# A graph and mixture-of-experts kernel on one core: staging of stored rows, the order of POOL's work in the first FFN, the place of a zeroing, and the gate stage's products

## The chip, the cores and the metric

The kernel runs on one core of a Trainium2 chip. The metric is the device time of one execution in microseconds, the median of several runs.

## The reference, cut to what matters

Four blocks run over x, 6250 nodes of 256 values, with 100000 edges. `_layernorm` is a layer norm without scale and shift.

```python
x = x + mlp(concat[ln(x), mean of edge_attr over a node's edges, u[0]])        # 448 -> 512 -> 256
x = x + moe0(ln(x))      # one routing for all rows, 2 of 8 experts, GELU, then layer norm with gamma, beta
x = x + gcn(ln(x))       # h = ln(x) @ W; out[dst] += h[src] * dis[src] * dis[dst]
x = x + moe1(ln(x))      # top 1 of 8 experts per row by x @ gate_w + gate_b, capacity 977,
                         # y = (relu(x @ w1 + b1) @ w2 + b2) * probability; dropped rows get 0
```

## The kernel before, in words

Rows are handled in groups of two tiles of 125 (GT = 2, P = 125, G = 25 groups). Each engine has its own program, and semaphores order them. `in_turns` writes the first and last groups out and puts the rest into a loop. The stages follow each other, with overlap at the seams:

1. **Edge sums** (to about 1310 us). For 80 blocks of 10 x 125 edges ScalarE fills the place columns (`low_column`, L636 to L639), and POOL puts the rows into sorted order in DRAM (`put_rows`, L989), 10 indirect DMAs a block, four blocks in flight. TensorE and ScalarE compute the hidden term of x meanwhile (`hidden_x`), interleaved with `low_column`; that part begins after XH_AT blocks and needs the bias product L1926 on weights loaded after block 28. Then TensorE sums the sorted rows by node (`bucket_sums`, L1984).
2. **The first MLP** (1310 to 1480).
3. **The first FFN** (to about 1900), on values split into a high and a low part. For group g TensorE runs the transposes of group g-2 (L2067), the hidden products of group g+1 in four quarters (L2088 to L2090), and the output of group g (L2111 to L2113). ScalarE writes GELU (L794) and the high half h_hi (L787), POOL the low half h_lo (L1028). VectorE takes the output (L1538), a layer norm (L1406 to L1413, POOL's root L998, L1545 and on), adds to x, takes a second layer norm with a second root, and writes xh (L1559). POOL's order for group g is quoted here:

```python
root(s_vB, s_rB, g, ...)                  # first norm of group g-1
hidden0_lo(g + 1, 1 - s, range(4))        # four h_lo subtractions
root(s_v2, s_r2, g, ...)                  # second norm of group g-1
h_lo_part(g - 2)
```

4. **Messages** (1932 to 2585). dst is sorted in this data, so the branch `in_order_sums` is taken. VectorE sets one-hot selections (`select_edges`, L1598 to L1606), TensorE multiplies (L2143, L2152) and sums windows of gathered rows (L2133), POOL gathers rows (L1064) whose indices ScalarE copies (`sources`, L831). The sums lie in `big`, which a memset (L1686) sets to zero before the branch. VectorE then waits for the kept ends to come back (s_back).
5. **Adding and gate** (2586 to 2720). TensorE transposes the sums, VectorE adds them to x (L1650). SP stores each group of x twice as soon as it is added: to `x3_rows` (L594), from which the experts gather, and to `out` (L595). For the gate, VectorE takes mean and variance (L1720 to L1725), copies the mean into `row3`, POOL writes the root into `row3` (L998), VectorE writes xh (L1709), TensorE transposes (L2212), ScalarE copies (L894), TensorE multiplies with the gate weights (L2222) into one bank for all 50 tiles. One addition of the bias follows (L1733), then softmax, ranks and slots (to L1810). SP writes `row3` (mean, root, probability) as three columns of `x3_rows` (L600) and loads the experts' weights (L610).
6. **The experts** (from 2741). POOL gathers rows (L1120), TensorE multiplies (L2257 and on), POOL scatters into `out`.

Of the kernel before, what the change touches and what calls it, by code (L numbers as in the profile page):

```python
# [5 lines left out]
P = 125  # L6
# [42 lines left out]
XH_AT = 30  # L49
# [60 lines left out]
def build(nc, a, out):  # L110
# [3 lines left out]
    with ctx:  # L114
# [221 lines left out]
        row3 = xg_area[:, 16 * T:(16 + XW - D) * T].rearrange("p (t c) -> p t c", t=T)  # L336
# [9 lines left out]
        prob = row3[:, :, PROB - D]  # L346
# [66 lines left out]
        s_v3, s_r3, s_x3, s_t3, s_t3e, s_l3, s_l3e = sem("ln3_var"), sem("ln3_rstd"), sem("ln3_rows"), sem("ln3_T_in_psum"), sem("ln3_T_in_sbuf"), sem("gate_in_psum"), sem("gate_in_sbuf")  # L413
# [43 lines left out]
        def _(sp):  # L457
# [124 lines left out]
            with sp.Else():  # L582
                sp.wait_ge(s_branch, 1)
# [12 lines left out]

            in_turns(sp, steps, store_x3, G, 2, 3, 2)
            sp.wait_ge(s_gate, 2)
            with nc.allow_non_contiguous_dma(reason="three columns of the experts' rows"):
                sp.dma_start(x3_v[:, :, D:XW], row3).then_inc(s_prob, 16)  # L600


            def load_expert(e, s=None):
                s = e % 2 if s is None else s
                if isinstance(e, int) and e < 2:
                    if e == 0:
                        sp.wait_ge(s_gate, 4)
# [15 lines left out]
        def _(act):  # L623
# [319 lines left out]
            for i in range(2):  # L943
                act.wait_ge(s_rows[i], 16 * ((G + 1 - i) // 2))
# [10 lines left out]
        def _(pool):  # L955
# [139 lines left out]
            def gate_roots(g, s=None):  # L1095
                s = g % 2 if s is None else s
                root(s_v3, s_r3, g + 1, row3[:, bass.ds(g * GT, GT), 1:2].rearrange("p t a -> p (t a)"), var[:, s, :])
# [56 lines left out]
        def _(dve):  # L1154
# [465 lines left out]
            def in_order_sums():  # L1620
                v.tensor_copy(near[:, 0:2 * P], iota_f[:, :]).then_inc(s_tabs, sorted_.up())
# [13 lines left out]
                settle(sorted_)  # L1635
                for r in range(len(RANGES)):
# [49 lines left out]
            v.memset(big[:, 0:2 * NB], 0.0).then_inc(s_dve, st.up())  # L1686
            settle()
# [15 lines left out]
            def ln3_rows(g, s):  # L1703
# [3 lines left out]
                for t in range(GT):  # L1707
                    n = bass.ds(g * GT + t, 1)
                    i_ = v.tensor_scalar(xh[:, s, t, :], x[:, n, :].rearrange("p a d -> p (a d)"),  # L1709
                                         mv[:, s, t, 0:1], row3[:, n, 1:2].rearrange("p a c -> p (a c)"),  # L1710
                                         ALU.subtract, ALU.mult)
                i_.then_inc(s_x3, 1)

            def gate_group(g, s=None):
                fixed = isinstance(g, int)
                s = g % 2 if s is None else s
                settle()
                dve.nop(nofuse=True)
                for t in range(GT):
                    v.bn_stats(stat[:, s, t, :], x[:, bass.ds(g * GT + t, 1), :].rearrange("p a d -> p (a d)")).then_inc(s_dve, st.up())  # L1720
                settle_fixed()
                for t in range(GT):
                    v.bn_aggr(mv[:, s, t, :], stat[:, s, t, :]).then_inc(s_dve, st.up())
                settle()
                v.tensor_scalar(var[:, s, :], mv[:, s, :, 1:2].rearrange("p t a -> p (t a)"), EPS, None, ALU.add).then_inc(s_v3, 1)  # L1725
# [591 lines left out]
```

## Time and profile before

| | |
|---|---|
| median of 3 runs | 3175.92 us (3170.86 to 3181.34) |
| the profiled execution's own time | 3175.92 us |
| its span | 3174.1 us |
| busy: TensorE, VectorE, ScalarE, POOL | 2284.6, 2044.1, 863.4, 2067.8 us |
| granted TensorE clock, mean | 0.826 |
| bytes moved | 358.6 MB, 113 GB/s over the span |

The shares say little, as each stage has a limit of its own. The profile lists instructions by engine and line of the kernel, with what ended the idle time ahead of them in brackets. PE is TensorE, DVE VectorE, ACT ScalarE, POOL GpSimd, and SPq the queue of SyncE.

### The profile page before, as it was taken

Reading aid. Unit: us, or ns where it says so; the run is one execution under the profiler, and the core shown is the slowest. Engines: PE = TensorE matmul, PEld = TensorE weight load, DVE = VectorE, ACT = ScalarE, POOL = GpSimd, SP = SyncE. Lnnn points to the kernel's source line nnn. Section 1 sums busy time; section 2 is a strip of 40 time slices with the busy share of each in tenths; the row PEclk is TensorE's granted clock in tenths of the full one; section 3 lists DMA queues with packets and bytes.
Section 4 is the critical chain, followed back from the end, with each engine's and each line's share of the span. In section 5 each row is a group of like instructions: output and inputs, shape, how many; then the busy total and the mean of one; then the engine's idle time right before and its main releaser. Section 6 shows DMA issues by size and latency. Waiting matters only on the chain.

```text
span 3174.1 us, 49123 instructions
## 1 busy us (share of the span) xinstructions
PE 2284.6 (72%) x14349; PEld 2096.1 (66%) x14350; DVE 2044.1 (64%) x3305; ACT 863.4 (27%) x2246; POOL 2067.8 (65%) x1707
## 2 busy tenths in 40 slices
PE   0000047779899995997889984777887877798997
PEld 0000036668888885775889873666676767798997
DVE  8889976732323332465788876765665567488987
ACT  0000012210000000132545442344454421354543
POOL 5777877777777775010555545567788742488886
PEclk9999998865555555698999996899999895699999
DMA  6543345455444452122011114566777753423231
GB/s 202 151 115 94 81 124 152 146 163 123 114 114 117 113 136 71 50 77 66 20 49 51 51 61 139 140 165 187 193 197 190 192 146 112 86 63 84 63 90 33
DMA packets 341517, 358.60 MB, mean 113 GB/s; under 512 B 209280, under 2 KB 248560, under 8 KB 341125
## 3 DMA queue, kind: packets, MB, share of 16 engines
q1 hardware_dynamic: 209538, 196.84, 21.3%
q0 software_dynamic: 105984, 93.52, 13.0%
q10 hardware_dynamic: 25853, 66.46, 6.8%
q8 instruction: 75, 1.23, 0.2%
q14 instruction: 67, 0.55, 0.1%
HBM read 234.90 MB, written 122.85 MB: 113 GB/s over the span
## 4 chain that ended last, share of the span: by engine, by line
PE 35%; POOL 25%; issue 15%; DVE 13%; DMA 4%; DVEq 4%; SPq 4%; ACT 1%; another core or an unknown queue 0%; POOLq 0%; ACTq 0%
POOL sorted L989 18%; PE ps L1984 13%; PE ps L2133 4%; POOL h_lo L1028 3%; PE ps L2033 3%; PE ps L2152 3%; PE ps L2143 3%; DVEq L1596 2%; DVE hT L1606 2%; DVE yb L1874 2%; PE ps L2011 2%; POOL rstd L998 1%; SPq L595 1%; SPq L594 1%; DMA big<-x_rows,idx_a 1%
## 5 line engine op out<-in xcount | busy, mean ns | idle before, releaser
L1064 POOL DMA_INDIRECT mid<-h_rows,idx_a x400 | 485.5, 1214 | 172.5 <-issue 113.7
L1984 PE MATMUL ps<-big 128*128 128x65 f32 x2380 | 528.6, 419 | 87.5 <-issue 49.7
L1984 PEld LDWEIGHTS ps<-big 128*128 128x128 f32 x2380 | 514.0, 331 | 103.2 <-issue 102.4
L1361 DVE COPY mid<-big 128x28 f32 (+1 forms) x85 | 22.6, 266 | 448.2 <-PE ps L1984 306.8
L998 POOL TENSOR_TENSOR rstd<-var,neg_half 125x2 f32<-125x2 f32 (+1 forms) x75 | 63.2, 843 | 373.1 <-DVE var L1413 373.0
L989 POOL DMA_INDIRECT sorted<-yb,idx_a x200 | 239.6, 1198 | 83.9 <-issue 60.5
L989 POOL DMA_INDIRECT sorted<-wk,idx_a x200 | 238.1, 1191 | 60.9 <-issue 60.9
L989 POOL DMA_INDIRECT sorted<-xh,idx_b x200 | 237.9, 1190 | 60.9 <-issue 60.6
L989 POOL DMA_INDIRECT sorted<-mid,idx_b x200 | 237.9, 1190 | 60.9 <-issue 60.3
L2152 PE MATMUL ps<-adj,h_in_r 128*128 128x304 f32 (+3 forms) x980 | 244.2, 376 | 38.3 <-issue 36.1
L1606 DVE TENSOR_TENSOR hT<-ps,mid 128x608 bf16<-128x608 f32 (+3 forms) x245 | 255.1, 1041 | 0.1
L1897 PE MATMUL ps<-ones,ends 125*49 125x1 f32 x16 | 2.6, 230 | 343.5 <-DVE ends L1214 343.5
L2143 PE MATMUL ps<-hT,mid 128*128 128x288 bf16 (+3 forms) x637 | 146.2, 335 | 130.7 <-DVE hT L1606 108.7
L1897 PEld LDWEIGHTS ps<-ones,ends 125*49 125x49 f32 x16 | 1.9, 177 | 347.2 <-DVE ends L1214 332.0
L2133 PEld LDWEIGHTS ps<-mid 125*128 125x128 f32 x1600 | 218.8, 217 | 2.3 <-issue 1.5
L2152 PEld LDWEIGHTS ps<-adj,h_in_r 128*128 128x128 f32 x980 | 173.8, 212 | 68.6 <-issue 53.1
L2133 PE MATMUL ps<-mid 125*128 125x96 f32 x1600 | 216.9, 298 | 1.2 <-issue 1.2
L847 ACT ACTIVATE adj<-ps 128x304 fp32r<-128x304 f32 (+3 forms) x245 | 111.1, 457 | 373.4 <-PE ps L2143 276.3
L1598 DVE TENSOR_TENSOR mid<-hT,mid 128x2 f32<-128x2 f32 (+3 forms) x294 | 45.8, 161 | 217.0 <-PE ps L2143 107.5
L1107 POOL TENSOR_TENSOR h_lo<-x,h_hi 128x500 fp32r<-128x500 f32 x128 | 166.3, 1328 | 24.8 <-ACT h_hi L913 22.4
L1028 POOL TENSOR_TENSOR h_lo<-ends,h_hi 128x500 fp32r<-128x500 f32 x100 | 142.4, 1440 | 50.5 <-ACT h_hi L787 48.1
L1362 DVE TENSOR_TENSOR big<-ps,big 128x1792 f32<-128x1792 f32 x85 | 171.5, 2018 | 0.0
(333 smaller groups left out, 6534.4 us busy)
## 6 DMA issues: line engine op xcount, KB each, us to landing
h_in_r<-h_parts SPq DMA_DIRECT2D x245, 256.0 KB
big<-sorted ACTq DMA_DIRECT2D x85, 469.0 KB
sorted<-hT SPq DMA_DIRECT2D x73, 469.0 KB
mid<-in_L_ffn_w SPq DMA_DIRECT2D x16, 1024.0 KB
hid_x<-hT ACTq DMA_DIRECT2D x25, 500.0 KB
mid<-hid_x SPq DMA_DIRECT2D x25, 500.0 KB
h_parts<-h_part_r SPq DMA_DIRECT2D x25, 500.0 KB
mid<-h_rows,idx_a POOLq DMA_INDIRECT x400
```

Of the source, the lines that this page charges most:

```text
L847: act.activation(adj[:, s, 0:w], ps[:, 2 + s, 0:w], ACT.Copy).then_inc(s_adje, 1)
L989: nc.gpsimd.indirect_dma_start(sorted_rows[c], bass.IndirectOffsetOnAxis(to_row[k][:, i:i + 1], 0), va[k][:, i, :], None).then_inc(s_put[k ...
L1028: nc.gpsimd.tensor_tensor(h0_lo[:, s, m, :], h0_whole[:, s, m, :], h_hi[:, s, m, :].bitcast(f32), ALU.subtract).then_inc(s_hBlo, 1)
L1064: nc.gpsimd.indirect_dma_start(mg4[:, s, i, :], None, h_rows, bass.IndirectOffsetOnAxis(idx4[:, s, i:i + 1], 0)).then_inc(s_gk[s], 16)
L1107: nc.gpsimd.tensor_tensor(h_lo[:, s, m, :], h_whole[:, m, :], h_hi[:, s, m, :].bitcast(f32), ALU.subtract).then_inc(s_hlo, 1)
L1362: v.tensor_tensor(node_hot[:, s % 2], lo_near.unsqueeze(1).to_broadcast([BR, GA, BR]), rows2[:, s, :, CW:CW + 1].to_broadcast([BR, GA, BR] ...
L1606: v.tensor_tensor(dst_sel[:, s, 0:n * w].rearrange("p (k w) -> p k w", w=w), near[:, 0:w].unsqueeze(1).to_broadcast([BR, n, w]), dst_rel[: ...
L1984: i_ = mm(banks[:, bass.ds(o_, CW)], node_hot[:, s % 2, i, :], rows2[:, s, i, 0:CW], start=False, stop=True, skip_group_check=True)
L2033: i_ = mm(ps[0:P, 4 + s, t * D:(t + 1) * D], hT[:, s, m, t * P:(t + 1) * P], wA2[:, m, :], start=(m == 0), stop=(m == 3))
L2133: i_ = mm(ps[:, 4 + s, c * WN:(c + 1) * WN], mg4[:, slot, i, c * 128:(c + 1) * 128], onto[:, slot, i, :], start=(i == 0), stop=(i == HW - 1))
L2143: i_ = mm(ps[:, 2 + s, 0:w], node_sel[:, s, k, :], dst_sel[:, s, k * w:(k + 1) * w], start=(k == 0), stop=(k == n - 1))
L2152: i_ = mm(ps[:, c, 0:w], h_in_r[:, slot, k, c * 128:(c + 1) * 128], adj[:, s, 0:w], start=(first and k == 0), stop=(last and k == 1))
```

## The change

It has five parts.

- XH_AT goes from 30 to 28: the hidden term of x begins two blocks earlier on ScalarE. The 16 blocks interleaved with it stay 16.
- In the first FFN, POOL does h_lo of quarters 0 and 1 of group g+1 ahead of the first root, and quarters 2 and 3 after it.
- The zeroing of `big` moves from ahead of the wait for s_back to the start of `in_order_sums`, behind it. The wait for its end stands ahead of the first selection.
- ScalarE copies x, mean and root of each group into one of two staging buffers in `mid`; SP stores 258 columns of `x3_rows` from there, after it stored x to `out`. The first of these stores now waits for the group's variance instead of the addition. The probabilities follow as one column. The waits for all these stores move from ScalarE to SP, ahead of the experts' weights.
- The gate products of a group go to bank 6 or 7 by turns, and VectorE adds the bias for each group, three groups later. The root is written to `rstd`, and the copies of the mean go.

```diff
-XH_AT = 30
+XH_AT = 28
...
+        stage = mid[0:P, 0:2 * GT * XW].rearrange("p (s t d) -> p s t d", s=2, t=GT)
...
             def store_x3(g, s=None):
                 n = bass.ds(g * GT, GT)
-                sp.wait_ge(s_upd, UPD + g + 1)
-                sp.dma_start(x3_v[:, n, 0:D], x[:, n, :]).then_inc(s_rows[s], 16)
+                sp.wait_ge(s_v3, g + 1)
                 sp.dma_start(out_v[:, n, :], x[:, n, :]).then_inc(s_base, 16)
+                sp.wait_ge(s_x3c, g + 1)
+                sp.dma_start(x3_v[:, n, 0:PROB], stage[:, s, :, 0:PROB]).then_inc(s_rows[s], 16)
...
-                sp.dma_start(x3_v[:, :, D:XW], row3).then_inc(s_prob, 16)
+                sp.dma_start(x3_v[:, :, PROB:XW], prob.unsqueeze(2)).then_inc(s_prob, 16)
...
             def gate_copy(g, s=None):
+                act.wait_ge(s_r3, g + 1)
+                n = bass.ds(g * GT, GT)
+                if not (isinstance(g, int) and g < 2):
+                    act.wait_ge(s_rows[s], uses(g, s, 16) - 16)
+                act.activation(stage[:, s, :, 0:D], x[:, n, :], ACT.Copy)
+                act.activation(stage[:, s, :, MEAN:MEAN + 1], mv[:, s, :, 0:1], ACT.Copy)
+                act.activation(stage[:, s, :, RSTD:RSTD + 1], rstd[:, s, :].unsqueeze(2), ACT.Copy).then_inc(s_x3c, 1)
                 act.wait_ge(s_t3, g + 1)
...
             def ffn0(g, s=None):            # POOL
+                if not (fixed and g == G - 1):
+                    hidden0_lo(g + 1, 1 - s, (0, 1))
                 if not (fixed and g == 0):
                     root(s_vB, s_rB, g, rstd[:, 1 - s, :], var[:, 1 - s, :])
                 if not (fixed and g == G - 1):
-                    hidden0_lo(g + 1, 1 - s, range(4))
+                    hidden0_lo(g + 1, 1 - s, (2, 3))
...
             def in_order_sums():            # VectorE
+                v.memset(big[:, 0:2 * NB], 0.0).then_inc(s_branch, 1)
                 v.tensor_copy(near[:, 0:2 * P], iota_f[:, :]).then_inc(s_tabs, sorted_.up())
...
                 settle(sorted_)
+                dve.wait_ge(s_branch, 1)
                 for r in range(len(RANGES)):
                     select_edges(r, 0, r * TB, 0)
...
-            v.memset(big[:, 0:2 * NB], 0.0).then_inc(s_dve, st.up())
-            settle()
             dve.wait_ge(s_back, 64)
...
+            def logits(g, s):
+                dve.wait_ge(s_l3, g + 1)
+                v.tensor_tensor(gate3[:, 0, bass.ds(g * GT, GT), :], ps[0:P, 6 + s, 0:GT * E].rearrange("p (t e) -> p t e", t=GT),
+                                gb[:, :].unsqueeze(1).to_broadcast([P, GT, E]), ALU.add).then_inc(s_l3e, 1)
```

## Rows read from the trace of the kernel before

**Rows 1.** Busy time by stretch: from:to, length, engines (instructions), clock, DMA share, GB/s

```profile
1540.00:1880.00 340.00, 308.45 (x2379) 300.02 (x2378) 283.65 (x487) 173.37 (x394) 194.20 (x155) 0.97 0.15 48
2160.00:2560.00 400.00, 322.64 (x2035) 272.38 (x2035) 234.34 (x545) 183.38 (x534) 319.23 (x264) 0.91 0.72 192
2612.00:2674.00 62.00, 58.19 (x288) 57.80 (x289) 48.10 (x199) 14.56 (x25) 18.53 (x25) 0.51 0.34 112
```

**Rows 2.** Waits of POOL from 0 to 1240 us: total, times, longest

```profile
POOL sorted L989 <- ACT idx_b L639: 24.0, 3, 23.4
```

**Rows 3.** Timeline of the edge sums: start, length, engine, line, operation [idle before <-releaser]

```profile
426.60 1.65 PE L1926 MATMUL ps<-u,mid 128*128 128x1 f32 x7 [9.71 <-DMA mid<-in_L_gnn_W]
...
456.70 1.19 POOL L989 DMA_INDIRECT sorted<-yb,idx_a  x1 [0.30 <-issue]
...
1241.37 6.23 PE L1984 MATMUL ps<-big 128*128 128x65 f32 x28 [27.70 <-DVE big L1362]
```

**Rows 4.** Timeline of VectorE in the first FFN

```profile
1555.21 1.67 DVE L1559 TENSOR_SCALAR xh<-x,mv,rstd 125x256 f32<-125x256 f32 x2 [0.81 <-POOL rstd L998]
...
1710.31 1.71 DVE L1559 TENSOR_SCALAR xh<-x,mv,rstd 125x256 f32 x2 [1.89 <-POOL rstd L998]
...
1716.95 1.77 DVE L1545 TENSOR_SCALAR wk<-yb,mv,rstd 125x256 f32<-125x256 f32 x2 [0.59 <-POOL rstd L998]
...
1725.08 0.17 DVE L1413 TENSOR_SCALAR var<-mv 125x2 f32<-125x2 f32 x1
1726.15 1.57 DVE L1559 TENSOR_SCALAR xh<-x,mv,rstd 125x256 f32 x2 [0.90 <-POOL rstd L998]
```

**Rows 5.** Timeline of ScalarE, second quarter of h_hi in the same turn

```profile
1717.99 0.62 ACT L787 ACTIVATE h_hi<-ends 128x500 fp32r<-128x500 f32 x1
```

**Rows 6.** POOL's timeline, both roots of that turn; last, all h_lo (min/median/max ns)

```profile
1715.70 1.22 POOL L998 TENSOR_TENSOR rstd<-var,neg_half 125x2 f32<-125x2 f32 x1 [4.16 <-DVE var L1413]
...
1725.32 0.70 POOL L998 TENSOR_TENSOR rstd<-var,neg_half 125x2 f32<-125x2 f32 x1 [2.04 <-DVE var L1413]
...
L1028 POOL TENSOR_TENSOR h_lo<-ends,h_hi x100: 1241/1276/1730, 1516.7 to 1875.9; 128x500 fp32r<-128x500 f32 x100
```

**Rows 7.** Timeline of VectorE in the tail of that stage, no h_lo beside it

```profile
1883.89 0.74 DVE L1545 TENSOR_SCALAR wk<-yb,mv,rstd 125x256 f32<-125x256 f32 x2 [0.81 <-POOL rstd L998]
...
1888.05 0.17 DVE L1413 TENSOR_SCALAR var<-mv 125x2 f32<-125x2 f32 x1
```

**Rows 8.** Chain of waits in a slow stretch of TensorE, first and last of 17, and after

```profile
1698.41 0.15 PE ps L2088
...
1700.26 0.21 PE ps L2088
...
1701.76 0.19 PE ps L2089
1701.94 0.12 PE ps L2090
```

**Rows 9.** VectorE around the wait for s_back, and waits of POOL from 1940 to 2160 us

```profile
1903.60 10.69 DVE L1686 MEMSET big<- 128x12756 f32 x1 [2.61 <-issue]
1932.37 0.42 DVE L1621 COPY ps<-lo_iota 128x250 f32<-128x250 f32 x1 [18.08 <-issue]
...
POOL mid L1064 <- ACT idx_a L831: 40.9, 16, 3.9
```

**Rows 10.** Timeline from the first store to the experts' first product

```profile
2587.51 0.34 SPq L594 DMA_DIRECT2D x_rows<-x  x1
...
2612.42 0.17 DVE L1725 TENSOR_SCALAR var<-mv 125x2 f32<-125x2 f32 x1
...
2673.55 0.59 ACT L894 ACTIVATE xTg<-ps 128x500 f32<-128x500 f32 x1 [1.82 <-PE ps L2212]
...
2676.72 0.57 DVE L1733 TENSOR_TENSOR mid<-ps,gb 125x400 f32<-125x400 f32 x1 [7.18 <-PE ps L2222]
...
2697.39 2.08 SPq L595 DMA_DIRECT2D out<-x  x1
...
2702.03 18.34 SPq L610 DMA_DIRECT2D mid<-in_L_ffn_w  x1
...
2720.19 0.17 DVE L1810 COPY idx_a<-wk 125x8 uint32<-125x8 uint32 x1
...
2741.51 0.55 PE L2257 MATMUL ps<-xT_hi,w_hi 128*128 128x250 f32 x1 [0.64 <-DVE xT_lo L1821]
```

More of the change, by code:

```diff
@@ L334, in build @@
         tab = mid[0:P, 0:2 * K * GT * D].rearrange("p (s k t d) -> p s k t d", s=2, k=K, t=GT)
-        row3 = xg_area[:, 16 * T:(16 + XW - D) * T].rearrange("p (t c) -> p t c", t=T)
+        stage = mid[0:P, 0:2 * GT * XW].rearrange("p (s t d) -> p s t d", s=2, t=GT)
         lo_hot, o = cut(big, P, 0, 2 * EB * P)
@@ L345, in build @@
         g50 = xg[:, :, :, :].rearrange("p s t d -> p (s t d)")[:, 0:16 * T].rearrange("p (k t) -> p k t", k=16)
-        prob = row3[:, :, PROB - D]
+        prob = g50[:, 13, :]
         tile_end = g50[:, 14, 0:E]
@@ L592, in store_x3 @@
                 n = bass.ds(g * GT, GT)
-                sp.wait_ge(s_upd, UPD + g + 1)
-                sp.dma_start(x3_v[:, n, 0:D], x[:, n, :]).then_inc(s_rows[s], 16)
+                sp.wait_ge(s_v3, g + 1)
                 sp.dma_start(out_v[:, n, :], x[:, n, :]).then_inc(s_base, 16)
+                sp.wait_ge(s_x3c, g + 1)
+                sp.dma_start(x3_v[:, n, 0:PROB], stage[:, s, :, 0:PROB]).then_inc(s_rows[s], 16)
             in_turns(sp, steps, store_x3, G, 2, 3, 2)
             sp.wait_ge(s_gate, 2)
-            with nc.allow_non_contiguous_dma(reason="three columns of the experts' rows"):
-                sp.dma_start(x3_v[:, :, D:XW], row3).then_inc(s_prob, 16)
+            with nc.allow_non_contiguous_dma(reason="a column of the experts' rows"):
+                sp.dma_start(x3_v[:, :, PROB:XW], prob.unsqueeze(2)).then_inc(s_prob, 16)
             def load_expert(e, s=None):
@@ L606, in load_expert @@
                     if e == 0:
+                        for i in range(2):
+                            sp.wait_ge(s_rows[i], 16 * ((G + 1 - i) // 2))
                         sp.wait_ge(s_gate, 4)
@@ L942, in _ @@
             act.wait_ge(s_base, 16 * G)
-            for i in range(2):
-                act.wait_ge(s_rows[i], 16 * ((G + 1 - i) // 2))
             act.wait_ge(s_wE[0], 64)
@@ L1096, in gate_roots @@
                 s = g % 2 if s is None else s
-                root(s_v3, s_r3, g + 1, row3[:, bass.ds(g * GT, GT), 1:2].rearrange("p t a -> p (t a)"), var[:, s, :])
+                root(s_v3, s_r3, g + 1, rstd[:, s, :], var[:, s, :])
             in_turns(pool, steps, gate_roots, G, 2, 3, 2)
@@ L1716, in gate_group @@
                 s = g % 2 if s is None else s
+                if not (fixed and g < 2):
+                    dve.wait_ge(s_x3c, g - 1)
                 settle()
[L1718 to L1725, printed above, removed]
-                v.tensor_copy(row3[:, bass.ds(g * GT, GT), 0:1], mv[:, s, :, 0:1]).then_inc(s_dve, st.up())
+                ln_stats(lambda t: x[:, bass.ds(g * GT + t, 1), :].rearrange("p a d -> p (a d)"), s, stat, mv, var, s_v3,
+                         None if fixed and g < 3 else lambda: logits(g - 3, 1 - s))
                 if not (fixed and g == 0):
@@ L1731, in _ @@
             ln3_rows(G - 1, (G - 1) % 2)
-            dve.wait_ge(s_l3, G)
-            v.tensor_tensor(gate3[:, 0], ps[0:P, 6, 0:T * E].rearrange("p (t e) -> p t e", t=T),
-                            gb[:, :].unsqueeze(1).to_broadcast([P, T, E]), ALU.add).then_inc(s_l3e, 1)
-            dve.wait_ge(s_l3e, 1)
+            for g in (G - 3, G - 2, G - 1):
+                logits(g, g % 2)
+            dve.wait_ge(s_l3e, G)
             def tt(o_, i0, i1, op):
@@ L2213, in T3, with gate_mm @@
                 i_.then_inc(s_t3, 1)
-            def gate_mm(g):
-                s = g % 2
-                if g < G - 1:
+            def gate_mm(g, s=None):
+                s = g % 2 if s is None else s
+                if not (isinstance(g, int) and g == G - 1):
                     T3(g + 1, 1 - s)
                 pe.wait_ge(s_t3e, g + 1)
+                if not (isinstance(g, int) and g < 2):
+                    pe.wait_ge(s_l3e, g - 1)
                 for t in range(GT):
                     for c in range(2):
-                        i_ = mm(ps[0:P, 6, (g * GT + t) * E:(g * GT + t + 1) * E], xTg[:, s, c, t * P:(t + 1) * P], gw[:, c, :], start=(c == 0), stop=(c == 1))
+                        i_ = mm(ps[0:P, 6 + s, t * E:(t + 1) * E], xTg[:, s, c, t * P:(t + 1) * P], gw[:, c, :], start=(c == 0), stop=(c == 1))
                 i_.then_inc(s_l3, 1)
             T3(0, 0)
-            for g in range(G):
-                gate_mm(g)
+            in_turns(pe, steps, gate_mm, G, 2, 3, 2)
             pe.wait_ge(s_gate, 3)
```

9 lines of the change are left out of this document (3 added, 6 removed).

## The prediction

> **What bounds the kernel now.** I read the kernel stage by stage, since the change touches five places that are far apart. The table by stretch comes first [rows 1]. The reader is to see there that the engine that limits is another one in each stage. Then I read, for each place the change touches, who waits there for whom.
>
> In the first 1240 us POOL puts rows without a break. It waits 24 us for ScalarE in all, nearly all of it in one wait, and apart from that only the 0.3 us of issue between two puts [rows 2, 3]. TensorE, which sums the sorted rows, has run out of them before the end: it sits idle 27.7 us before its last chunk [rows 3]. So POOL sets the end of this stage.
>
> In the stage of the first FFN (1540 to 1880) TensorE is busy 91%, but it does not set the pace [rows 1]. The pace is a loop of VectorE and POOL: xh (L1559), the next group's variance (L1413), POOL's root (L998), the normalising (L1545 and on), a second variance, a second root, xh again. One turn takes (1727.72 - 1556.88) / 11 = 15.53 us, from the ends of the L1559 rows [rows 4].
>
> In the message stage (1940 to 2585) POOL is busy 80% from 2160 on, which is the share it has in a row of puts without a break (1.19 us and 0.3 of issue), so it is at its limit there. Between 1940 and 2160 it waits 40.9 us for ScalarE [rows 1, 3, 9]. In the gate stage the SP queue stores all rows of x twice from 2587.5 to 2699.5, at a flat 112 GB/s and 34% of the DMA engines [rows 1, 10].
>
> **Part 1: XH_AT 30 to 28.** The hidden term of x starts two blocks (2 x 14.9 us) earlier on ScalarE, and TensorE's bucket sums with it. POOL's puts stay as they are as long as ScalarE delivers. The bias product it now waits for (L1926) starts at 426.6, and POOL needs block 28 at 456.7, after 28 us [rows 3]. TensorE's idle time before the last chunk only grows from 27.7 to some 58 us. Cost 0. If TensorE were the bound, this would give up to 30 us; that is a rival below.
>
> **Part 2: POOL's order in the first FFN.** Two of the four subtractions h_lo of group g+1 move ahead of the root of group g-1. POOL is idle 4.16 us before that root [rows 6], which looks like room. But the data are not there in that time. The second quarter of h_hi is written from 1717.99 to 1718.61, while the root ran at 1715.70 [rows 5, 6]. And those quarters can't come earlier, because TensorE makes the hidden group g+1 only after the transposes of group g-2, and these wait for xh of g-2. So the loop becomes: xh, transposes, three quarters of the hidden product, h_hi, two h_lo, root, VectorE, xh. Everything in it is serial.
>
> The new turn, laid on the turn that starts when L1559 ends at 1712.02: h_hi of quarter 1 ends at 1718.61; one h_lo is 1.28 us (the median) [rows 6] and ends at 1719.95; the root is 0.70 (it took 1.22 where x_lo ran beside it, which is past by then) and ends at 1720.67. L1545 starts at 1720.7 instead of 1716.95: +3.75 us.
>
> Something comes back. From the start of L1545 to the end of the second L1413 VectorE took 8.30 us with four h_lo beside it, and 4.33 us in the tail of the stage where none ran [rows 4, 7]. So each h_lo costs VectorE 0.99 us. With two left after the root it is 4.33 + 1.98 = 6.31 us, a gain of 1.99. The turn becomes 15.70 + 3.75 - 1.99 = 17.46 us, 1.93 above the mean of 15.53.
>
> The Trainium skill (SBUF — State Buffer, on the shared port pair) says that a VectorE operation with two SBUF inputs and a GpSimd operation that reads SBUF exclude each other for a whole instruction. The trace agrees in kind with 0.99 us for a h_lo of 1.28; by the rule the gain of the two moved ones would be up to 2.56 us and the turn 16.9 us.
>
> To this comes the clock. TensorE has about 308.45 / 340 x 15.53 = 14.1 us of work per turn, which would be 81% of it. The stretch nearest to that, busy 80.7%, has a granted clock of 0.91, against 0.97 in this stage now [rows 1]. So 18% of the time, 3.1 us per turn, would be at the lower of the two levels; a product takes 0.21 us there and 0.12 above [rows 8], so some 1.3 us are lost. Of the 14.1 us of work about 5.2 (transposes and three quarters) lie in the new loop, so 0.5 us counts if the slow stretches fall evenly. The one in the rows came right after a pause, and the pause now ends where the loop enters TensorE, so I take 1.0. The bounds are 0 and 1.6, which is that whole slow stretch (17 products, 0.09 us each) inside the loop.
>
> The loop has 23 such turns (POOL's groups 1 to 23). 23 x (1.93 + 1.0) = +67 us; bounds 23 x 1.93 = 44 and 23 x 3.53 = 81.
>
> **Part 3: the zeroing of the sums.** It takes 10.69 us and runs now at 1903.60, in VectorE's wait for the kept ends, which ends at 1932 [rows 9]. It moves behind that wait, ahead of every table and of the first selection. Nothing covers it there. TensorE's first product waits for the selection, ScalarE's index copies are queued behind TensorE's products, and POOL's gathers wait for them (the 40.9 us). POOL has no slack to take it back, as it is at its limit after 2160. +10.7 us; lower bound 5, if POOL's first blocks, which do not depend on VectorE, absorb part of it.
>
> **Part 4: the stores and the gate stage.** Now x is stored as soon as each group's sum is added, from 2587.5. After, the store to out waits for the variance of its group (the first L1725 is at 2612.42), and that to x3_rows for a staging copy on ScalarE besides. Both are still 250 rows of 1 KB per group. The queue moves no faster: 50 stores in 112 us, flat while TensorE and VectorE do quite different things. Started at 2612.6, they are issued by about 2725 instead of 2699.5: +25.
>
> The Trainium skill (DMA: Bandwidth & Descriptors, how many engines) says that a copy from SP is spread over the largest number of engines up to 16 that divides the slowest dimension, which is 5 for 125 partitions. The trace agrees: 34% of 16 engines is 5.4. By that rule the engines in use are full, and no order of issue gains on them.
>
> Besides, the gate stage is now tied to the stores: there are two staging buffers, and ScalarE's copy of group g waits until that of g-2 is written. Queued behind that wait on ScalarE are its transpose copies, on which TensorE and the logits depend, and VectorE waits for the copies in turn; behind SP's new waits stand only the later stores and the experts' loads. So each group takes two stores, 4.56 us, instead of the 2.4 us (0.59 + 1.82) that a group takes on ScalarE's row now [rows 10]. The store of group 22 (the 46th) lands at about 2614.5 + 46 x 2.28 = 2719.4. ScalarE's copies of group 24 (an estimated 1.1 us for the three, by the 0.59 of L894 for 500 elements), its transpose copy (0.6) and the gate products (an estimated 1.7) follow, so the softmax starts at 2723.4 instead of 2676.7: +46.7. The chain to the slot indices is unchanged, 2720.2 becomes 2766.9, and POOL's gathers start then. Four of them at 1.5 us (1.19 and 0.3, as the puts of rows 3), an estimated 3 us to land, and 1.5 us on VectorE put the first product of the experts at 2777.4, instead of 2741.5, where the weights were the last to arrive [rows 10]. So 10.8 of the 46.7 us are hidden behind what the weights' wait was; their own loads leave the queue behind the probabilities' column, as now, some 20 us after the stores, and are in about 13 us later, near 2761. +36 us. Bounds: 25, the stores' shift alone, and 50, if rows of 1032 bytes take longer or if the hidden part stays exposed. The moved logits, the copies into row3 that go, and the root that is written elsewhere lie inside the 4.56 us and cost nothing; without that cover they would be below 25 x 0.2 us.
>
> **Sum.** 67 + 10.7 + 36 = +114 us on the profiled execution's 3175.9 us (its span of 3174.1 and 1.8 around it), which is also the median of the runs: 3290 us. A measurement of this kernel tells 0.3%, some 10 us, from no change.
>
> **Rivals.**
> (a) The two h_lo do find their data in POOL's idle time. Then each turn saves 1.99 us of VectorE's delay and 0.52 of the root, 23 x 2.51 = 58 us, against 47 for parts 3 and 4: 3165 us, faster. It decides when the second quarter of h_hi ends more than 2.6 us before the root can start, and the trace has it 2.9 us after that. Chance 0.05: 0.03 faster, and 0.02 the same, where more than 36 us go in part 4.
> (b) The reordering changes nothing, as TensorE (91% busy) is the true bound and takes up the slack. For it speaks that share; against it that VectorE starts L1559 and L1545 right after a root each time, and works without a pause between [rows 4]. 3176 + 47 = 3223 us. Chance 0.08.
> (c) The stores are hidden, because the queue is limited by issue and runs ahead once the two kinds alternate differently: part 4 costs 0 to 10, 3255 to 3264 us. Against it stand the flat 112 GB/s. Chance 0.1.
> (d) TensorE's start two blocks earlier shortens the first stage by 30 us: 3260 us. Against it the 27.7 us of idle time. Chance 0.03.
> (e) The clock falls to the lower level in every turn and also outside the three quarters, or the stores get slower: above 3330 us. Chance 0.1.
> The forecast, 3245 to 3330 around 3290, has 0.64, and (c) and (d) end inside this range, which so holds 0.77. It takes in the sums of the bounds, 44 + 5 + 25 = 74 (3250 us) and 81 + 11 + 50 = 142 (3318 us). Faster 0.03, same 0.02, slower 0.95.
>
> **What would show it.** Right: L1559 comes every 18 to 19 us, with h_hi (L787) the releaser of h_lo ahead of the root; a memset of 10.7 us right after 1932 plus the shift, and the first selection behind it; stores at the same 112 GB/s from the first variance on, gate groups every 4.5 us. Wrong: turns of 15.5 us or less, stores above 130 GB/s, or a first stage that ends before 1300. I would be most wrong through the clock term, which is the only one without a row of its own.

## The result, and the profile after

| | before | after |
|---|---|---|
| median, 4 runs each on the same chip | 3176.46 us | 3277.19 us |
| ratio | | 1.0326, 95% interval 1.0309 to 1.0344 |
| profiled execution, its span | 3175.9, 3174.1 us | 3274.2, 3272.4 us |
| granted TensorE clock, mean | 0.826 | 0.825 |

The changed kernel is slower by 101 us in the medians and by 98.3 us in the two spans. The forecast was 3290 us, 13 us more than the median. All five places can be read in the trace. The line numbers of the changed kernel are a little higher: xh is L1568, POOL's root L1005, h_lo L1035.

First the table by stretch: from:to, length, busy time of PE, PEld, DVE, ACT and POOL, then granted clock, share of the DMA engines and GB/s. It answers to [rows 1].

```profile
1540.00:1880.00 340.00, 273.35 (x2092) 265.19 (x2093) 221.48 (x435) 153.00 (x348) 145.15 (x134) 0.96 0.13 42
2160.00:2560.00 400.00, 319.71 (x2044) 268.40 (x2044) 238.96 (x553) 184.09 (x534) 316.23 (x262) 0.94 0.71 192
2690.00:2770.00 80.00, 44.43 (x207) 42.89 (x208) 33.05 (x137) 21.91 (x68) 13.43 (x18) 0.50 0.34 112
```

In the first FFN every engine does less per microsecond: the loop got longer, and nobody is the bound. POOL in the message stage is as full as before. In the gate stage the stores move at 112 GB/s and 34%, exactly as before, but TensorE is busy 56% of it, where it was 94%.

Next the edge sums, TensorE's last wait and its last chunk, against [rows 3].

```profile
1239.64 6.23 PE L1990 MATMUL ps<-big 128*128 128x65 f32 x28 [34.50 <-DVE big L1371]
...
1292.64 6.23 PE L1990 MATMUL ps<-big 128*128 128x65 f32 x28 [0.49 <-issue]
```

The same wait was 27.70 us at 1241.37 before, so these rows begin 1.7 us earlier. It is the last wait for the sorted rows and not the last piece of work: eight more groups of 28 products follow, before and after. TensorE's idle time that ends with the sorted rows (releaser L1362, now L1371) grew from 37.5 to 64.4 us in all: the earlier start of TensorE became waiting, as forecast. But it is spread over five waits, and the longest is 34.50 us, where the prediction had some 58.

The loop of the first FFN, one turn of VectorE and POOL, against [rows 4 to 6].

```profile
1699.45 1.66 DVE L1568 TENSOR_SCALAR xh<-x,mv,rstd 125x256 f32 x2 [0.81 <-POOL rstd L1005]
...
1706.08 2.63 POOL L1035 TENSOR_TENSOR h_lo<-ends,h_hi 128x500 fp32r<-128x500 f32 x2 [5.43 <-ACT h_hi L789]
1708.66 0.70 POOL L1005 TENSOR_TENSOR rstd<-var,neg_half 125x2 f32<-125x2 f32 x1
1709.32 2.55 POOL L1035 TENSOR_TENSOR h_lo<-ends,h_hi 128x500 fp32r<-128x500 f32 x2
...
1709.39 2.63 DVE L1554 TENSOR_SCALAR wk<-yb,mv,rstd 125x256 f32<-125x256 f32 x2 [3.94 <-POOL rstd L1005]
1712.06 0.69 DVE L1556 TENSOR_TENSOR wk<-wk,gamma 125x512 f32<-125x512 f32 x1
...
1715.44 0.17 DVE L1422 TENSOR_SCALAR var<-mv 125x2 f32<-125x2 f32 x1
1716.51 1.57 DVE L1568 TENSOR_SCALAR xh<-x,mv,rstd 125x256 f32 x2 [0.90 <-POOL rstd L1005]
```

POOL waits 5.43 us for h_hi, does two h_lo, and only then the root, and VectorE has been idle for 3.94 us when it comes. The turn is 1716.51 - 1699.45 = 17.06 us. The two h_lo that are left behind the root delay the two VectorE operations of L1554 (2.63 us together instead of 0.74), and the next ones run free (0.69).

Two turns of the stage are longer. Below stand the starts of xh around them and the last xh of the stage, then a hidden product early and late in the first of these turns.

```profile
1610.52 1.57 DVE L1568 TENSOR_SCALAR xh<-x,mv,rstd 125x256 f32 x2 [0.90 <-POOL rstd L1005]
1629.92 1.67 DVE L1568 TENSOR_SCALAR xh<-x,mv,rstd 125x256 f32 x2 [0.81 <-POOL rstd L1005]
1648.35 1.58 DVE L1568 TENSOR_SCALAR xh<-x,mv,rstd 125x256 f32 x2 [0.90 <-POOL rstd L1005]
...
1946.98 0.74 DVE L1568 TENSOR_SCALAR xh<-x,mv,rstd 125x256 f32<-125x256 f32 x2 [0.81 <-POOL rstd L1005]
```

```profile
1613.76 0.41 PE L2094 MATMUL ps<-xB_hi,wB_hi 128*128 128x250 f32 x1
...
1617.94 0.28 PE L2094 MATMUL ps<-xB_hi,wB_hi 128*128 128x250 f32 x1
```

These turns take 19.40 and 18.43 us, and the slow products (0.41 instead of 0.28) lie at their beginning, right in the loop. The same pair comes once more, from 1818.79 on. The last xh started at 1900.26 before, so it is 46.7 us later.

The zeroing, against [rows 9].

```profile
1981.71 10.69 DVE L1630 MEMSET big<- 128x12756 f32 x1 [33.99 <-issue]
1992.31 0.40 DVE L1631 COPY ps<-lo_iota 128x250 f32<-128x250 f32 x1
...
1997.50 0.16 DVE L1607 TENSOR_TENSOR mid<-hT,mid 128x2 f32<-128x2 f32 x1 [0.79 <-DVE mid L1644]
...
2668.75 0.17 DVE L1422 TENSOR_SCALAR var<-mv 125x2 f32<-125x2 f32 x1
```

The first table copy comes 45.3 us after the last xh, where it was 32.1 us: 13.2 us more, of which 10.7 are the zeroing and 2.5 a later start for which the trace names no releaser. POOL's first gathers do not depend on it (1980.16, also 46.7 us later than before), but it waits 68.8 us for ScalarE instead of 58.9 in what follows. The first variance of the gate stage is at 2668.75 instead of 2612.42: 56.3 us, which is 46.7 and another 9.6. One pair of traces does not fix these 9.6 closely: with no change in the message stage, the two kernels with late h_lo and the one with one quarter, all shown below, have 2.7 to 8.5 us more than the kernel before from the last xh to the first variance.

The gate stage. The chain of waits in its middle (start, length, what):

```profile
2734.75 8.24 DMA x_rows<-mid
2742.99 0.02 issue
...
2743.96 0.04 SPq L595
2744.00 0.04 issue
...
2744.11 8.25 DMA x_rows<-mid
```

One of two buffers is free only when its store has landed, 8.24 us after the issue. With 1.1 us more until the next store of that buffer is issued, which holds the copies, this makes 9.36 us per two groups, 4.68 a group. The timeline of ScalarE and, further on, of the end of the stage, against [rows 10]:

```profile
2743.11 0.63 ACT L899 ACTIVATE mid<-x 125x512 f32 x1 [3.40 <-DMA x_rows<-mid]
...
2747.80 0.63 ACT L899 ACTIVATE mid<-x 125x512 f32 x1 [3.39 <-DMA x_rows<-mid]
```

```profile
2783.49 0.17 DVE L1723 TENSOR_TENSOR mid<-ps,gb 125x16 f32<-125x16 f32 x1 [4.30 <-PE ps L2230]
...
2826.53 0.17 DVE L1816 COPY idx_a<-wk 125x8 uint32<-125x8 uint32 x1
2826.61 4.62 DVE L1822 TENSOR_TENSOR w_lo<-mid,w_hi 128x1024 fp32r<-128x1024 f32 x4
2827.78 2.35 POOL L1129 DMA_INDIRECT big<-x_rows,idx_a  x1 [53.62 <-issue]
...
2840.02 0.56 PE L2264 MATMUL ps<-xT_hi,w_hi 128*128 128x250 f32 x1
```

From the first variance to the experts' first product it is 171.3 us, and was 129.1: 42.2 us more. So the spans split into 46.7 for the first FFN (with the 1.7 us gained ahead of it inside), 9.6 for the zeroing and 42.2 for the gate stage, 98.5 together, where the spans differ by 98.3; behind the first product of the experts nothing is lost or won.

### The profile page after: what moved, and what is told of

Its sections match the earlier page's. It is cut to its first block, busy times and chain, and to the rows that moved or that the text cites. A ratio compares the mean times of both kernels' runs of the same rounds, so it can differ in the third digit from the quotient of the medians.

```text
span 3272.4 us, 49254 instructions
## 1 busy us (share of the span) xinstructions
PE 2268.7 (69%) x14349; PEld 2076.5 (63%) x14350; DVE 2012.1 (61%) x3304; ACT 880.7 (27%) x2321; POOL 2037.9 (62%) x1707
## 4 chain that ended last, share of the span: by engine, by line
POOL 32%; PE 26%; issue 16%; DVE 13%; DMA 7%; DVEq 3%; ACT 2%; another core or an unknown queue 0%; SPq 0%; POOLq 0%; ACTq 0%
POOL sorted L996 27%; PE ps L2139 4%; DMA x_rows<-mid 3%; PE ps L2158 3%; PE ps L2039 3%; PE ps L2149 3%; DVEq L1605 2%; POOL h_lo L1035 2%; DVE hT L1615 2%; PE ps L1990 2%; DVE yb L1880 2%; PE ps L2017 2%; PE ps L2094 1%; PE ps L2096 1%; PE ps L2095 1%
## 5 line engine op out<-in xcount | busy, mean ns | idle before, releaser
L1990 PE MATMUL ps<-big 128*128 128x65 f32 x2380 | 528.5, 419 | 116.4 <-DVE big L1371 64.4
L1005 POOL TENSOR_TENSOR rstd<-var,neg_half 125x2 f32<-125x2 f32 (+1 forms) x100 | 71.5, 715 | 452.6 <-DVE var L1422 452.6
L1035 POOL TENSOR_TENSOR h_lo<-ends,h_hi 128x500 fp32r<-128x500 f32 x100 | 127.1, 1283 | 169.9 <-ACT h_hi L789 167.5
L1607 DVE TENSOR_TENSOR mid<-hT,mid 128x2 f32<-128x2 f32 (+3 forms) x294 | 45.7, 161 | 212.6 <-PE ps L2149 122.8
L2149 PEld LDWEIGHTS ps<-hT,mid 128*128 128x128 bf16 x637 | 52.6, 106 | 189.8 <-DVE hT L1615 139.5
```

Source lines behind the costliest of these rows:

```text
L1005: nc.gpsimd.tensor_tensor(out_, in_, neg_half[:, 0:in_.shape[1]], ALU.pow).then_inc(done, 1)
L1035: nc.gpsimd.tensor_tensor(h0_lo[:, s, m, :], h0_whole[:, s, m, :], h_hi[:, s, m, :].bitcast(f32), ALU.subtract).then_inc(s_hBlo, 1)
L1990: i_ = mm(banks[:, bass.ds(o_, CW)], node_hot[:, s % 2, i, :], rows2[:, s, i, 0:CW], start=False, stop=True, skip_group_check=True)
L2149: i_ = mm(ps[:, 2 + s, 0:w], node_sel[:, s, k, :], dst_sel[:, s, k * w:(k + 1) * w], start=(k == 0), stop=(k == n - 1))
```

## The experiments

Twelve kernels were run, in three sets of four; each ratio is to the kernel before on the same chip in the same set. The three sets ran the kernel before in 3251, 3181 and 3261 us, on other chips than the one with 3176, so only ratios, and lengths inside one stage, are compared over sets; "us" behind a ratio is that ratio less one, times 3176.

### One part at a time

**POOL's order alone**

```diff
+                if not (fixed and g == G - 1):
+                    hidden0_lo(g + 1, 1 - s, (0, 1))
                 if not (fixed and g == 0):
                     root(s_vB, s_rB, g, rstd[:, 1 - s, :], var[:, 1 - s, :])
                 if not (fixed and g == G - 1):
-                    hidden0_lo(g + 1, 1 - s, range(4))
+                    hidden0_lo(g + 1, 1 - s, (2, 3))
```

> Kernel before with only POOL's new order in the first FFN. My theory (all of the turn is one serial loop, xh, transposes, hidden, h_hi, two h_lo, root, VectorE): the turn becomes 17.07 us in most turns, as in the trace of the changed kernel, instead of 15.53; the last xh (L1559) starts 45 to 50 us later than 1900.26, and the time is 3176 + 48 = 3224 us, ratio 1.015. Rival (a), the two h_lo find POOL's idle time: 3176 - 58 = 3118 us. Rival (b), TensorE is the bound and takes up the slack: 3176 us. Rival of the clock as I sized it, 1.0 us a turn more: 3243 us.

Measured 1.0146 (1.0117 to 1.0175), +46 us; turns of 17.07 us, and three pairs of slow turns instead of two, at other places (the first is 19.74 and 18.45 us, from 1592.05 on). The serial loop stands, both rivals fall, and so does the clock term at 1.0 us a turn.

**The zeroing alone**, with the waits that go with it; the move itself:

```diff
             def in_order_sums():
+                v.memset(big[:, 0:2 * NB], 0.0).then_inc(s_branch, 1)
...
-            v.memset(big[:, 0:2 * NB], 0.0).then_inc(s_dve, st.up())
```

> Kernel before with only the zeroing moved behind the wait for the kept ends. Theory: 10.7 us of VectorE with nothing beside it, and POOL at its limit later in the message stage: first selection 10.7 us later and 3187 us, ratio 1.0034. Rival: POOL's first blocks absorb a part, 3181 us or less, ratio 1.0016. Rival: the zeroing is free there, 3176 us.

Measured 1.0027 (1.0010 to 1.0043), +9 us (3 to 14). It costs something; the interval does not tell 10.7 from 5. From the last xh to the first variance of the gate stage its trace has 772.9 us; the other three of this set, where the zeroing is as before, have 756.1, 762.4 and 762.9, which is 10 to 17 us less.

**The stores and the gate stage alone**, all edits of part 4, of which these are two:

```diff
-                sp.dma_start(x3_v[:, n, 0:D], x[:, n, :]).then_inc(s_rows[s], 16)
+                sp.dma_start(x3_v[:, n, 0:PROB], stage[:, s, :, 0:PROB]).then_inc(s_rows[s], 16)
...
+                act.activation(stage[:, s, :, 0:D], x[:, n, :], ACT.Copy)
...
```

> Kernel before with only part 4 (stores on the variance, staging buffers, gate products by group). Theory: the staged groups pass at 4.67 us each, softmax starts some 50 us later than 2677.3, of which about 10 were hidden behind the weights' wait: 3176 + 42 = 3218 us, ratio 1.013. Rival as I predicted it: +36, 3212 us. Rival (c), the stores are hidden: 3176 to 3186 us.

Measured 1.0119 (1.0092 to 1.0147), +38 us (29 to 47). From first variance to first product it is 171.34 us, as in the whole change (171.27). Rival (c) falls.

**XH_AT alone**

```diff
-XH_AT = 30
+XH_AT = 28
```

> Kernel before with only XH_AT 28 instead of 30. Theory: POOL's row of puts sets the end of the edge sums, and TensorE's idle time before its last chunk grows from 27.7 to some 58 us: 3176 us, ratio 1.000 (between 0.999 and 1.001). Rival (d), TensorE's start sets it: 3146 us, ratio 0.991.

Measured 1.0014 (0.9997 to 1.0030): no gain, and no difference that this tells. TensorE's idle time on those rows is 69.1 us in its trace, and POOL's last put of the edge sums starts at 1260.64, with the zeroing alone on the same chip at 1260.61. The four parts add up to 46 + 9 + 38 + 4 = 97 us, for 101 to 103 measured together.

### The loop of the first FFN

Four kernels move h_lo to other places, the rest is as before. A number in brackets is the quarter.

**One quarter ahead of the root**

```diff
+                    hidden0_lo(g + 1, 1 - s, (0,))
                     root(s_vB, ...)
-                    hidden0_lo(g + 1, 1 - s, range(4))
+                    hidden0_lo(g + 1, 1 - s, (1, 2, 3))
```

> Kernel before, with h_lo of quarter 0 alone ahead of the first root, quarters 1 to 3 behind it. If the loop is serial through h_hi: quarter 0 of h_hi ends some 1.4 us before quarter 1, and one h_lo fewer stands ahead of the root. The root then starts at about L1559's end + 5.2 (h_hi 0) + 1.3 = 6.5 us instead of 3.7 (before) and 8 (changed kernel): a turn of 15.53 + 2.8 - 1.0 (one h_lo fewer beside VectorE) = 17.3 us less what is saved in the shorter first root, some 16.5, and the first FFN 20 to 30 us longer: 3196 to 3206 us, about half of what two quarters cost. Rival: the loss comes from TensorE waiting for h_lo or from the clock, not from the root's delay; then one quarter costs nothing, 3176 us.

Measured 1.0225 (1.0208 to 1.0243), +71 us: more than with two quarters, not half of it. Where the clock stays up, xh comes 16.55 us after xh, as expected; but most turns take 18.1 or 19.4 us. TensorE's timeline in such a turn:

```profile
1706.33 1.10 PE L2069 MATMUL ps<-ident,xh 125*128 125x125 f32 x4 [2.83 <-DVE xh L1561]
...
1707.86 0.41 PE L2090 MATMUL ps<-xB_hi,wB_hi 128*128 128x250 f32 x1
...
1713.11 0.28 PE L2090 MATMUL ps<-xB_hi,wB_hi 128*128 128x250 f32 x1
```

Its granted clock is 0.50, the lower level, from 1706.0 to 1712.0 and 1.00 from 1714.0 to 1726.0. So the slow stretch begins at the end of the pause and lies whole in the loop: h_hi of quarter 0 ends 9.3 us after xh starts, and 6.6 us in the changed kernel.

**Three quarters ahead of the root**

```diff
+                    hidden0_lo(g + 1, 1 - s, (0, 1, 2))
                     root(s_vB, ...)
-                    hidden0_lo(g + 1, 1 - s, range(4))
+                    hidden0_lo(g + 1, 1 - s, (3,))
```

> Kernel before, with h_lo of quarters 0 to 2 ahead of the first root and only quarter 3 behind it. The serial loop without the clock: the third quarter of h_hi comes 1.4 us after the second, one h_lo fewer lies beside VectorE (-1.0): 17.07 + 0.4 = 17.5 us a turn, 23 x 2.0 = 45 us, 3221 us, ratio 1.014. If the clock does what it did with one quarter ahead (granted 0.88, turns of 18.1 and 19.4 us instead of 16.5, 2 us more each): ratio 1.029. That tells whether a longer pause of TensorE costs more clock, or whether it depends on the pattern.

Measured 1.0282 (1.0262 to 1.0301), +90 us, with turns of 18 to 20 us: again with the clock's loss. The stretch 1640 to 1880 of the changed kernel, of one quarter, and of three:

```profile
1640.00:1880.00 240.00, 192.71 (x1497) 186.81 (x1496) 159.24 (x308) 108.59 (x248) 104.50 (x97) 0.98 0.13 43
```

```profile
1640.00:1880.00 240.00, 201.83 (x1407) 196.24 (x1406) 159.97 (x286) 102.80 (x235) 99.08 (x92) 0.88 0.13 42
```

```profile
1640.00:1880.00 240.00, 193.71 (x1347) 188.32 (x1346) 126.44 (x266) 100.40 (x229) 96.92 (x89) 0.88 0.12 39
```

TensorE is busy 80%, 84% and 81%, and the clock is 0.98, 0.88 and 0.88. The first and the third have the same busy share and differ in clock. So the share of busy time does not foretell it (and a lower clock makes the same products longer, which is in the share), nor does the number of quarters (one and three fall in most turns, two in a few), nor the pause alone: nearly every turn of the changed kernel has a pause of 3.3 to 3.5 us ahead of its transposes, and the clock falls in four; with one quarter the pauses are 2.8 to 3.0 us, and it falls in most. What decides it stays open.

**Two quarters behind the second root, and all four**

```diff
                     root(s_vB, ...)
-                    hidden0_lo(g + 1, 1 - s, range(4))
+                    hidden0_lo(g + 1, 1 - s, (0, 1))
                     root(s_v2, ...)
+                    hidden0_lo(g + 1, 1 - s, (2, 3))
```

In the second of the two kernels nothing stands between the roots, and range(4) behind them.

> Kernel before, with h_lo of quarters 0 and 1 between the roots and 2 and 3 behind the second root. Theory (VectorE's loop with POOL sets the turn, and h_lo beside it costs VectorE 1.0 us each): between the first root and xh two h_lo fewer lie beside VectorE, so the turn is 2.0 us shorter, 15.53 to 13.5, where TensorE's 14.1 us of work a turn becomes the bound: 14.1 to 14.5 us a turn, 23 x 1.0 to 1.4 = 23 to 33 us faster, 3143 to 3153 us. Rival: the late h_lo lie beside xh and the next transposes and only move the contention: 3176 us. Rival: TensorE's output of the next group waits for them: slower.

> Kernel before, with all four h_lo behind the second root. Theory: no h_lo beside the two norms, VectorE's part is 4.33 instead of 8.30 us, so by the loop alone the turn would be 11.6 us; TensorE's 14.1 us bound it: 14.1 to 14.5, 3143 to 3153 us, if TensorE's output of group g+1 does not wait for the late h_lo. Rival: the four h_lo (5.1 us) now end after TensorE needs them, or hold up the next first root: the gain is less than with two late, or a loss.

Measured 1.0020 (1.0005 to 1.0036) and 1.0020 (1.0008 to 1.0033): no gain, 6 us lost. The turn stays 15.5 us. VectorE and POOL with all four late:

```profile
1716.99 0.74 DVE L1545 TENSOR_SCALAR wk<-yb,mv,rstd 125x256 f32<-125x256 f32 x2 [0.59 <-POOL rstd L998]
...
1721.15 0.17 DVE L1413 TENSOR_SCALAR var<-mv 125x2 f32<-125x2 f32 x1
1722.22 2.49 DVE L1559 TENSOR_SCALAR xh<-x,mv,rstd 125x256 f32 x2 [0.91 <-POOL rstd L998]
1724.64 2.61 DVE L1531 TENSOR_SCALAR wk<-x,mv,rstd 125x256 f32 x2
```

```profile
1722.07 5.03 POOL L1028 TENSOR_TENSOR h_lo<-ends,h_hi 128x500 fp32r<-128x500 f32 x4
```

From L1545 to the second variance VectorE now takes 4.33 us, as in the tail [rows 7], instead of 8.30. But the h_lo block xh (2.49 instead of 1.57) and the two operations behind it (L1531 2.61 instead of 0.72, L1535 1.66 instead of 0.69). The delay is moved, not removed; in either place VectorE loses about 1 us a h_lo. The Trainium skill (SBUF — State Buffer, "SBUF: two separate sides") says that the pair of ports is held for a whole instruction and the loser fully blocks; the trace agrees in kind, as L1531 takes 2.61 instead of 0.72 us beside two h_lo.

### The gate stage

**Eight staging buffers in the changed kernel**

```diff
-        stage = mid[0:P, 0:2 * GT * XW].rearrange("p (s t d) -> p s t d", s=2, t=GT)
+        stage = mid[0:P, 0:8 * GT * XW].rearrange("p (s t d) -> p s t d", s=8, t=GT)
...
             def gate_copy(g, b=None):
...
-                    act.wait_ge(s_rows[s], uses(g, s, 16) - 16)
+                    act.wait_ge(s_rows[b], g * 2 - b * 2)
```

Each buffer has a semaphore of its own; six are those of the branch for unsorted data, which does not run here.

> Changed kernel with eight staging buffers instead of two, all else as in it. Theory (the two buffers tie ScalarE's copies, and behind them the gate products, to the landing of the stores): the copies run eight groups ahead of the landings instead of two, so the softmax starts 6 x 4.6 = 28 us sooner after the first store; the stores themselves move at the same 112 GB/s and end when they did; the experts' first product then waits for the weights behind the stores, so that 12 to 20 us are gained: 3257 to 3265 us. Rival 1: the landing of 8.2 us, not the bandwidth, sets 4.67 us a group, and more in flight makes the stores faster: a pace of 2 to 4 us a group, stores done 15 us or more sooner, 3245 us or less. Rival 2: the gate stage is not tied to the stores: 3277 us.

Measured 1.0278 (1.0261 to 1.0295), that is 15 us less than the whole change (the two intervals allow 4 to 26). From first variance to first product it is 163.9 us, 7.4 less. ScalarE waits no more for stores, and the stores are no faster (the last is 119 us after the first), so rival 1 falls. But the softmax starts only 13.7 us sooner after the first variance, not 28: a group still takes 3.9 us (first to last variance 93.4 us over 24), where it was 2.2 before the change. Something else holds the stage. Nor do all of the 13.7 us reach the experts, as the end of the stage shows (SP, VectorE, ScalarE):

```profile
2807.65 11.73 SPq L612 DMA_DIRECT2D mid<-in_L_ffn_w  x1
...
2822.18 0.17 DVE L1817 COPY idx_a<-wk 125x8 uint32<-125x8 uint32 x1
...
2833.01 3.90 ACT L912 ACTIVATE w_hi<-mid 128x1024 fp32r<-128x1024 f32 x4 [51.92 <-DMA b2E<-in_L_ffn_b]
```

The weights are loaded behind the last stores and are in 10.8 us after the slot indices. The first product comes 19.8 us after these, where it is 13.5 in the changed kernel. So 6.3 us go to the weights, and the gate chain alone would have come out near 157.5 us.

**The gate products and the bias by groups, alone**

```diff
+            def logits(g, s):
+                dve.wait_ge(s_l3, g + 1)
+                v.tensor_tensor(gate3[:, 0, bass.ds(g * GT, GT), :], ps[0:P, 6 + s, 0:GT * E]...
...
+                ln_stats(..., s, stat, mv, var, s_v3, None if fixed and g < 3 else lambda: logits(g - 3, 1 - s))
...
+                    pe.wait_ge(s_l3e, g - 1)
+                        i_ = mm(ps[0:P, 6 + s, t * E:(t + 1) * E], ...
```

> Kernel before, with only the gate products into two banks by turns and the bias added group by group, three groups later; stores as before. New theory, from the run with eight buffers, where the gate stage takes 4.15 us a group though no store holds it: VectorE adds the bias of group g-3 before it can finish group g, that needs TensorE's products of g-3, which stand behind its transposes of g-2, and those need VectorE's xh of g-2. So VectorE and TensorE take turns, 4.1 us a group instead of 2.4: softmax starts 25 x 1.7 = 42 us later, of which some 10 are hidden behind the weights, +30 us, ratio 1.010. My prediction's theory: the moved logits are hidden or cost under 25 x 0.2 = 5 us: ratio 1.000 to 1.002.

Measured 1.0086 (1.0065 to 1.0107), +27 us; slot indices 149.8 us after the first variance instead of 107.8, first product 163.4 instead of 129.1. One turn of VectorE and TensorE:

```profile
2728.33 0.73 DVE L1709 TENSOR_SCALAR xh<-x,mv,xg 125x256 f32 x2
...
2729.12 1.09 PE L2210 MATMUL ps<-ident,xh 125*128 125x125 f32 x4 [1.79 <-DVE xh L1709]
...
2730.01 1.69 PE L2222 MATMUL ps<-gw,xTg 128*125 128x8 f32 x8
...
2731.90 0.17 DVE L1716 TENSOR_TENSOR mid<-ps,gb 125x16 f32 x1 [2.07 <-PE ps L2222]
...
2732.84 0.73 DVE L1709 TENSOR_SCALAR xh<-x,mv,xg 125x256 f32 x2 [0.19 <-issue]
```

VectorE waits for the products of group g-3; these stand behind the transposes of g-2, which need xh of g-2; and xh of g-1 stands behind the bias. The addition takes 0.17 us, and the ring 4.5 in this turn and 4.1 as the mean of all groups (first to last variance 99.1 us over 24). In the changed kernel with eight buffers, which has no copy of the mean in it, the ring takes 4.1 to 4.2 us in the middle of the stage.

**The stores on the variance, alone**

```diff
-                sp.wait_ge(s_upd, UPD + g + 1)
+                sp.wait_ge(s_v3, g + 1)
```

> Kernel before, with the stores waiting for the variance of their group instead of the addition, and nothing else of part 4 (no staging buffers, one addition of the bias). Theory: the first store is 25 us later, all 50 run at the same 112 GB/s, the gate stage itself is untouched (softmax as before), and the experts' first product waits for the weights behind the stores: +25, 3176 + 25 = 3201 us, ratio 1.008. Rival: the stores have slack behind the slot indices and hide some of it: +10 to 15 us, ratio 1.004.

Measured 1.0077 (1.0055 to 1.0099), +24 us; first variance to first product 153.0 us, 23.9 more. The lower bound of part 4 stands.

**The column store on ScalarE's queue**, in the kernel before, to see whether the 18.3 us in [rows 10] can be had:

```diff
-                sp.dma_start(x3_v[:, :, D:XW], row3).then_inc(s_prob, 16)
+                act.dma_start(x3_v[:, :, D:XW], row3).then_inc(s_prob, 16)
```

> Kernel before, with the store of the three columns issued by ScalarE instead of SP, so that the experts' weights do not stand behind it in SP's queue (there a load took 18.3 us to issue). Theory: the weights arrive before the slot indices at 2720.2, and the first product of the experts comes some 13.5 us after these, as in the changed kernel: 2733.7 instead of 2741.5, 8 us faster, ratio 0.9975. Rival: the columns share the DMA engines with the weights, which come no earlier: ratio 1.000.

Measured 1.0011 (0.9997 to 1.0025): no gain. SP's queue, POOL and ScalarE:

```profile
2783.24 3.12 SPq L607 DMA_DIRECT2D mid<-in_L_ffn_w  x1
```

```profile
2818.62 1.29 POOL L1120 DMA_INDIRECT big<-x_rows,idx_a  x1 [72.13 <-issue]
```

```profile
2805.27 3.90 ACT L902 ACTIVATE w_hi<-mid 128x1024 fp32r<-128x1024 f32 x4 [46.54 <-DMA b2E<-in_L_ffn_b]
```

The weights' load is issued in 3.1 us instead of 18.3, and the split of the weights, which waits for them (last row), starts 113.2 us after the first variance instead of 120.1: they are in 6.9 us sooner. But POOL's first gather, which waits for the columns to land, comes 18.8 us behind the slot indices instead of 3.8, and the first product 8.2 us later in the stage. The wait went to the columns. No version tried beats the kernel before.

## Why the prediction was right, and where not

**XH_AT** (0): right. The experiment alone says 1.0014, TensorE's idle time took the earlier start, though not in the one wait where I had put it.

**POOL's order** (+67, measured +46.7 in the trace and +46 alone): the serial loop was right, the clock term was mis-sized, and the turns a little. Without the clock I had 17.46 us a turn, measured are 17.07: h_hi of quarter 1 ends 6.3 us behind xh's end instead of 6.6, and VectorE's part is 6.2 us for 6.31. I had also taken the mean of 11 turns, 15.53 us, and 23 of them. Between the first and the last xh there are 22 turns that changed, the last two being the tail (11.1 and 11.2 us in both kernels). They took 15.33 us each before and take 17.40, 45.7 us in all: some 35 from 21 turns of 17.03 for 15.36, 7.4 from the clock, 3.1 from the first turn (17.60 for 14.49). The first xh is 1.1 us later. The clock got 1.0 us a turn in the sum. Measured are two pairs of slow turns, each (19.40 - 17.07) + (18.43 - 17.07) = 3.7 us, so 7.4 over the stage or 0.3 a turn; with POOL's order alone there were three pairs, some 11 us. I had taken a clock of 0.91 from another stage with the same busy share; the changed kernel has that share in this stage (80% from 1540 to 1880) and a clock of 0.96. That the slow stretch lies in the loop when it comes was right, and with one quarter ahead it costs more than my upper bound of 1.6: turns of 18.1 and 19.4 instead of 16.5.

My account of VectorE's contention was right for two h_lo moved into its idle time (its gain is in the 17.07). In the expectations of the two late orders it was wrong, where I took it as a loop to be shortened at will: with two or four late, nothing is gained. VectorE's part fell from 8.30 to 6.22 us, by 2.08, where I had 1.99. The Trainium skill (SBUF — State Buffer, "SBUF: two separate sides") has a lock that is held for the whole of an instruction; an estimate by it is a gain of 2.56 us at most, two h_lo of 1.28 us.

**The zeroing** (+10.7, measured 9.6 and 9): right in size and in the path, within the spread named above. VectorE's tables came 13.2 us later, and 9.6 of these reached the gate stage; that POOL's gathers, which ran ahead, took up the rest fits the rows and is not shown.

**The stores and the gate stage** (+36, measured +42.2 and +38): size about right, one step wrong. Right were the same 112 GB/s, the later start (alone +24), and the tie of ScalarE's copies to the landing of the store of g-2: softmax 50.0 us later in the stage for 46.7, at 4.67 us a group for 4.56 (of the sum for 2723.4, the terms written out make 2722.8). The hidden part was 7.8 us instead of 10.8; the first gathers ran beside the split of the weights on VectorE and took 2.35 and 1.89 us. Wrong was that the moved logits cost nothing, or below 25 x 0.2 us if uncovered. They form a ring of VectorE and TensorE that alone costs 34.3 us in the stage (27 in the ratio). It stayed unseen in the sum because the stores' 4.67 us a group lie over its 4.1 to 4.2 in the changed kernel. I priced the operation and not the wait that it brings: I had not asked what VectorE has behind that wait.

So the three causes of part 4 do not add. In the traces the late stores alone are 24 us, the logits ring alone 34, and the whole with two buffers 42.2. With eight buffers it is 34.8, and there the weights behind the stores come last: by the gate chain alone it would be some 28, an estimate.

**The rivals.** (a) and (b) fall with POOL's order alone (+46 and not -58 or 0), (c) with the gate stage alone, (d) with XH_AT alone. (e) did not come in the changed kernel, but it is real: it came with one and three quarters.

The total of 3290 for 3277 is so the sum of one term 20 us too large and one 6 too small, and that they partly cancel is luck.

## What to carry to other kernels

Idle time ahead of an instruction is room for another only if that one's data are there in it; look up when its input is written, and whether that input stands behind the very result that is waited for. An operation of 0.17 us that brings a wait is priced by what is queued behind the wait and by who feeds it: if they feed each other, the two engines take turns. Several causes that hold the same stage do not add; the longest is seen, and taking it away shows the next (here 42 to 35 us, as the weights behind the late stores then came last).

## What was not expected of the hardware

- TensorE's granted clock fell to its lower level in nearly every turn with one and with three quarters ahead of the root (0.88), and in four turns of 24 with two quarters (0.98 from 1640 to 1880, 0.96 from 1540), at 80 to 84% busy in all. With one h_lo ahead of the root the loop holds less work than with two, and the kernel is slower (+71 against +46 us).
- A store of 250 rows lands 8.2 us after its issue in the gate stage, while two stores pass each 4.67 us: two buffers just keep pace with the queue.
- A store of 6250 short rows on a queue of its own did not land sooner: issued at 2760.72, while other stores still ran, the columns let POOL's first gather start only at 2818.62, 15 us later behind the slot indices than before, while the weights came 6.9 us sooner. Whether the stores and loads beside it or the other queue slowed it is not shown.
